# Mutual attention of a two-layer decoder taken two batches at a time, its weights and first loads placed in the stage before it

### What does this kernel compute?

```python
# x: (32, 100, 256); ctx_1024: (32, 361, 256); H = 256
def _L0_xattn_ref(char_emb, subword_emb, ...):          # char_emb = x, subword_emb = ctx_1024
    scores = einsum('bqh,bkh->bqk', linear(char_emb, Wq_c, bq_c), linear(subword_emb, Wk_s, bk_s)) * scale
    char2sub = einsum('bqk,bkh->bqh', softmax(scores), linear(subword_emb, Wv_s, bv_s))
    scores2 = einsum('bqh,bkh->bqk', linear(subword_emb, Wq_s, bq_s), linear(char_emb, Wk_c, bk_c)) * scale
    sub2char = einsum('bqk,bkh->bqh', softmax(scores2), linear(char_emb, Wv_c, bv_c))
    sub2char = _interp_linear(sub2char, 100)             # 361 rows to 100
    gate = sigmoid(concat([char2sub, sub2char]) @ Wg.T + bg)
    return gate * char2sub + (1 - gate) * sub2char

x = _layernorm(x + linear_attention(x))                  # layer 0, all in float32
x = _layernorm(x + _L0_xattn_ref(x, ctx_1024, ...))
x = _layernorm(x + routed_ffn(x))
# layer 1: causal heads, relative cross attention, quantised feed-forward
```

### What was edited?

Two batches share a turn, so the loop has 16 turns where it had 32. The u products, the row projection, the value products and the gate take 200 columns, and the stored tiles behind them are twice as wide; scores, softmax, weighted sums and transposes stay by batch. The row term of the first scores becomes one column, `ps_col`, that goes into the bias of the exponential; that of the second scores is put into the bank by one product of 300 columns ahead of the scores. Weight loads, constants, the first two pairs of context, and the products of the weights (with the bias as a 257th column) move into the linear stage, whose `ps_qk` banks the mutual stage shares. The in-place normalised rows are written later in a turn, and `xn` two turns ahead. The diff, cut to its core:

```diff
+class MutualAhead:
...
+    def load_pair(self, sp, t):
+        D, R, STEP, CH, L = self.D, self.R, self.STEP, self.CH, self.L
+        v, nat = t.parity, self.io["ctx_1024"]
+        for h in range(2):
+            sp.dma_start(self.ctx_nat[:, v, h], bass.AP(nat.tensor, nat[bass.ds(2 * t.i + h, 1)].offset,
+                                                        [[D, R], [STEP * D, CH], [1, D]])).then_inc(self.s_ctx[v], 16)
+        sp.dma_start(self.ctx_T[:, v].rearrange("p b c l -> p (b c) l"),
+                     self.io["ctxT"].rearrange("b (c p) l -> p b c l", p=P)[
+                         :, bass.ds(2 * t.i, 2)].rearrange("p b c l -> p (b c) l")).then_inc(self.s_ctx[v], 16)
+    def load(self, sp):
...
+        for t in range(2):
+            self.load_pair(sp, Turn(t, t, 0))
+        sp.dma_start(self.w_gT[:], io["L0_xattn_WgT"].rearrange("(c p) d -> p c d", p=P)).then_inc(s_w, 16)
+        sp.dma_start(self.interp[:], io["interp"]).then_inc(s_w, 16)
+    def constants(self, pool):
...
+    PAIRS = (("Wq_c", "Wk_s"), ("Wk_c", "Wq_s"))
+
+    def product(self, n, c):
+        x, y = self.PAIRS[n]
+        for o in range(self.KC):
+            self.nc.tensor.matmul(self.banks[:, 2 * n + c, 0:self.D + 1], self.w[x][:, o, c * P:(c + 1) * P],
+                                  self.w_more[y][:, o, :], start=(o == 0), stop=(o == self.KC - 1))
+    def bias_products(self):
...
-def linear_attention(nc, io, keep):
+def linear_attention(nc, io, keep, ahead):
...
+        ps_qk = ahead.banks
         ps_v = m.ps("ps_v", [P, 1, 512])
...
+            ahead.load(sp)
...
+            ahead.constants(pool)
...
 
             def turn(t):
                 b, nxt = t, t + 1
+                at_end = isinstance(t.i, int) and t.i == TURNS - 1
                 if b.within(TURNS):
                     values_and_scores(b)
                 for half in range(2):
+                    if at_end:
+                        if half == 0:
+                            pe.wait_ge(ahead.s_const, ahead.CONST)
+                        ahead.product(0, half)
                     if nxt.within(TURNS):
...
+            ahead.bias_products()
 
         @block.vector
         def _(dve):
...
+        ps_side = [halves(banks[:, n]) for n in range(2)]
+        ps_s1 = banks[:, 2]
+        ps_col = ps_s1[0:S, 400:401]
+        ps_sub = banks[0:R, 3, 0:CH * S].rearrange("p (c s) -> p c s", c=CH)
+        ps_rows = banks[:, 3, 304:304 + N]
+        ps_y, ps_z = halves(ps_x[:, 0]), halves(ps_x[:, 1])
+        ps_xT, ps_gate = halves(ps_v), halves(ps_g)
+        ps_out = ps_v[0:S].rearrange("p (h d) -> p h d", h=2)
...
             def load(t):
             def load(t):
+                sp.wait_ge(s_y, t.i - 1)
+                sp.wait_ge(s_s2, 2 * t.i - 2)
+                ahead.load_pair(sp, t)
+
+            turns(sp, load, 2, 2, NP, NP)
...
+            act.wait_ge(s_mul, 1)
+            nc.scalar.copy(a_w[:, 0], banks[:, 0:2, 0:D + 1]).then_inc(s_mul_sb, 1)
...
             def turn(t):
+                prev, nxt, far = t + -1, t + 1, t + 2
+                if prev.within(NP):
                     dve.wait_ge(s_ge, prev.i + 1)
                     nc.vector.tensor_scalar(gate_e[:], gate_e[:], 1.0, None, ALU.add).then_inc(s_gd, 1)
                     dve.wait_ge(s_gd, prev.i + 1)
                     nc.vector.reciprocal(gate[:], gate_e[:]).then_inc(s_gate, 1)
+                if nxt.within(NP):
+                    for n in range(2):
+                        dve.wait_ge(s_u, 2 * nxt.i + n + 1)
+                        nc.vector.tensor_tensor(u[:, n], ps_side[n], a_b[:, n, :].unsqueeze(2).to_broadcast([P, KC, N]),
+                                                ALU.add).then_inc(s_u_sb, 1)
                     dve.wait_ge(s_rows, nxt.i + 1)
                     nc.vector.tensor_scalar(rows[:], ps_rows, row_b[:], None, ALU.add).then_inc(s_rows_sb, 1)
+                    for h in range(2):
+                        b = 2 * nxt.i + h
+                        nc.vector.tensor_scalar(at(y_nat, b), at(y_nat, b), mean[:, bass.ds(b, 1)],
+                                                rstd[:, bass.ds(b, 1)], ALU.subtract, ALU.mult).then_inc(s_xn_kept, 1)
+                if prev.within(NP):
+                    for h in range(2):
+                        b = 2 * prev.i + h
+                        dve.wait_ge(s_out, 2 * prev.i + 4)
+                        dve.wait_ge(s_xn_kept, b + 1)
+                        nc.vector.tensor_tensor(at(y_nat, b), ps_out[:, h, :], at(y_nat, b), ALU.add).then_inc(s_sum, 1)
+                    for h in range(2):
+                        b = 2 * prev.i + h
+                        dve.wait_ge(s_sum, b + 1)
+                        nc.vector.bn_stats(at(keep["stats"], b), at(y_nat, b)).then_inc(s_stats, 1)
+                if nxt.within(NP):
+                    first_maximum(nxt, 0)
+                    second_maximum(nxt, 0)
+                    first_weights(nxt, 0)
+                if t.within(NP):
+                    dve.wait_ge(s_mixed, t.i + 1)
+                for n in range(2):
+                    if t.within(NP):
+                        dve.wait_ge(s_cs, 2 * t.i + n + 1)
+                        nc.vector.tensor_tensor(cs[:, n * KC:(n + 1) * KC, :], ps_side[n],
+                                                bv[:, n * KC:(n + 1) * KC].unsqueeze(2).to_broadcast([P, KC, N]),
+                                                ALU.add).then_inc(s_cs_sb, 1)
+                    if n == 0 and nxt.within(NP):
+                        second_weights(nxt, 0)
+                if far.within(NP):
+                    if t.within(NP):
+                        dve.wait_ge(s_z, t.i + 1)
+                    normalise(far)
+                if nxt.within(NP):
+                    first_maximum(nxt, 1)
+                    second_maximum(nxt, 1)
+                    first_weights(nxt, 1)
+                    second_weights(nxt, 1)
+
+            turns(dve, turn, -1, 2, NP - 2, NP + 1)
...
+            def weights_turned(t, h):
+                pe.wait_ge(s_p1n, 2 * t.i + h + 1)
+                if h == 1:
+                    pe.wait_ge(s_p1T_sb, 2 * t.i + 1)
...
+            def project(n):
+                pe.wait_ge(s_xT_sb, n.i + 1)
+                for side in range(2):
+                    for c in range(KC):
+                        for k in range(KC):
+                            last = mm(ps_side[side][:, c, :], a_w[:, side, k, c * P:(c + 1) * P], xT[:, k, :], k, KC)
                     last.then_inc(s_u, 1)
+                for k in range(KC):
+                    last = mm(ps_rows, row_w[:, k, :], xT[:, k, :], k, KC)
+                last.then_inc(s_rows, 1)
+
...
+            def scores(n, h):
+                v = n.parity
+                if h == 0:
+                    pe.wait_ge(s_u_sb, 2 * n.i + 2)
+                    pe.wait_ge(s_ctx[v], 48 * n.half + 48)
+                    pe.wait_ge(s_rows_sb, n.i + 1)
+                else:
+                    pe.wait_ge(s_e1, 2 * n.i + 1)
+                for k in range(KC):
+                    mm(ps_s1[0:S, 0:L], u[:, 0, k, here(h)], ctx_T[:, v, h, k, :], k, KC)
+                mm(ps_col, rows[:, here(h)], sel_c[:], 0, 1).then_inc(s_s1, 1)
+                if h == 1:
+                    pe.wait_ge(s_e2, 2 * n.i + 1)
+                mm(ps_sub, sel_r[:], rows[:, here(h)].unsqueeze(1).to_broadcast([P, CH, S]), 0, 2)
+                for c in range(CH):
                     for k in range(KC):
+                        last = mm(ps_sub[:, c, :], ctx_T[:, v, h, k, c * STEP:c * STEP + R], u[:, 1, k, here(h)], k, KC,
+                                  start=False, stop=(c == CH - 1 and k == KC - 1))
+                last.then_inc(s_s2, 1)
+
+            def turn(t):
+                prev, nxt = t + -1, t + 1
+                if nxt.within(NP):
+                    rows_turned(nxt)
+                if t.within(NP):
+                    weights_turned(t, 0)
+                    weights_turned(t, 1)
+                if nxt.within(NP):
+                    project(nxt)
+                if t.within(NP):
+                    sums_y(t)
+                if prev.within(NP):
+                    pe.wait_ge(s_mixed, prev.i + 2)
+                    for h in range(2):
+                        for c in range(KC):
+                            last = nc.tensor.transpose(ps_out[:, h, c * P:(c + 1) * P], mixed[:, c, here(h)], ident[:])
+                        last.then_inc(s_out, 1)
+                if t.within(NP):
+                    sums_z(t)
+                if nxt.within(NP):
+                    scores(nxt, 0)
+                if t.within(NP):
+                    for side, (wn, src, ready) in enumerate((("WvT_s", yT, s_y_sb), ("WvT_c", zT, s_z_sb))):
+                        pe.wait_ge(ready, t.i + 1)
                         for c in range(KC):
                             for k in range(KC):
```

(215 more changed lines are left out.)

288 lines of the change are left out of this document (78 added, 210 removed).

### Where does the old version spend its time?

One profiled execution on the slowest core, in us unless ns is written; L12 is line 12 of the kernel. 1 busy time (PEld: TensorE's weight loads), 2 busy tenths in 40 slices (PEclk: granted clock), 3 DMA queues, 4 the chain that ended last, 5 costly groups with the idle time before them and its releaser, 6 DMA issues. The chain is left out here.

```text
span 2902.7 us, 55677 instructions
## 1 busy us (share of the span) xinstructions
PE 2443.1 (84%) x19216; PEld 1940.2 (67%) x19216; DVE 1547.8 (53%) x2951; ACT 1240.6 (43%) x2780; POOL 616.5 (21%) x723
## 2 busy tenths in 40 slices
PE   8969999996899999939994899999999998496047
PEld 5648888886799999927773566666666666353035
DVE  5844555556411111138993556656666555544875
ACT  2212222221133333316662555555555555435743
POOL 1101111114544444324442111211112111000000
PEclk9979999996799999969996999999999998698569
DMA  2112122216299999930003555555555553111211
GB/s 76 45 52 52 51 55 57 51 41 233 83 339 342 346 346 341 310 107 1 0 0 70 132 119 123 121 126 116 126 127 120 123 121 75 50 68 51 85 57 40
DMA packets 386699, 346.64 MB, mean 119 GB/s; under 512 B 70578, under 2 KB 365004, under 8 KB 384588
## 3 DMA queue, kind: packets, MB, share of 16 engines
q1 hardware_dynamic: 374348, 329.03, 39.7%
q0 software_dynamic: 12288, 16.79, 2.6%
HBM read 258.72 MB, written 87.05 MB: 119 GB/s over the span
## 5 line engine op out<-in xcount | busy, mean ns | idle before, releaser
L1974 ACT COPY rel_probT<-rel_ps_t 121x400 f32<-121x400 f32 x384 | 196.2, 511 | 260.8 <-PE rel_ps_t L2192 260.8
L2192 PE MATMUL rel_ps_t<-rel_ident,rel_prob 100*121 100x100 f32 x1536 | 249.5, 286 | 31.0 <-ACT rel_probT L1974 30.7
L2192 PEld LDWEIGHTS rel_ps_t<-rel_ident,rel_prob 100*121 100x121 f32 x1536 | 197.9, 187 | 105.7 <-ACT rel_probT L1974 76.3
L1986 ACT ACTIVATE rel_prob<-rel_ps_s,rel_nmx 100x361 f32<-100x361 f32 x512 | 264.7, 580 | 5.0 <-DVE rel_nmx L2075 4.9
L1141 PEld LDWEIGHTS moe_ps_h<-moe_xeT,moe_w 128*128 128x128 f32 x2048 | 240.0, 193 | 5.1 <-issue 1.9
L1141 PE MATMUL moe_ps_h<-moe_xeT,moe_w 128*128 128x128 f32 x2048 | 240.6, 276 | 1.3 <-DVE moe_xeT L1306 1.3
L2075 DVE TENSOR_REDUCE rel_nmx<-rel_ps_s 100x2 f32<-100x722 f32 x256 | 232.8, 909 | 8.8
L1141 PE MATMUL moe_ps_y<-moe_w,moe_hT 128*128 128x256 f32 x1024 | 231.5, 379 | 0.0
L2705 PE MATMUL ffd_ps_y<-ffn_w_dT,ffd_oq 128*100 128x256 f32 x384 | 86.3, 386 | 145.6 <-DVE ffd_oq L2650 140.0
L1141 PEld LDWEIGHTS moe_ps_y<-moe_w,moe_hT 128*128 128x128 f32 x1024 | 189.6, 190 | 23.2
L1132 ACT ACTIVATE moe_hT<-moe_ps_h,moe_b 128x128 f32<-128x128 f32 x512 | 142.9, 376 | 140.5 <-PE moe_ps_h L1141 140.1
(11 more groups left out here) (427 smaller groups left out, 5221.9 us busy)
## 6 DMA issues: line engine op xcount, KB each, us to landing
moe_w<-in_L_ffn_w SPq DMA_DIRECT2D x128, 1024.0 KB
rel_scores<-rel_r_ext SPq DMA_DIRECT2D x32, 818.8 KB
rel_r_key<-rel_scores SPq DMA_DIRECT2D x32, 818.8 KB
rel_weights<-rel_prob SPq DMA_DIRECT2D x128, 204.7 KB
rel_by_dist<-rel_weights SPq DMA_DIRECT2D x32, 400.0 KB
mut_ctx_nat<-in_ctx SPq DMA_DIRECT2D x32, 363.0 KB
mut_ctx_T<-in_ctxT SPq DMA_DIRECT2D x32, 361.0 KB
rel_ctx_T<-in_ctxT SPq DMA_DIRECT2D x32, 361.0 KB
```

The source lines that it names most:

```text
L1974: nc.scalar.copy(probT[:, pg % 2, c], ps_pT).then_inc(s_t_sb, 1)
L1986: last = nc.scalar.activation(prob[:, t.parity, slot, :], ps_s[0:S, j, 0:L], ACT.Exp, bias=nmx[:, slot:slot + 1])
L2192: last = nc.tensor.transpose(ps_pT[:, j, :], prob[:, pt.parity, QUAD * pg + j, c * STEP:c * STEP + R], ident[0:S, 0:S])
```

### How fast was the old version?

| what | value |
|---|---|
| median of three runs | 2900.47 us |
| the profiled execution's own time | 2904.39 us |
| its span in the profile | 2902.7 us, mean granted clock 0.916 |
| TensorE matmul busy over the span | 2443.1 us, 84% |
| VectorE busy over the span | 1547.8 us, 53% |
| ScalarE busy over the span | 1240.6 us, 43% |
| linear stage, from 0 to its last row operation | about 175 us |
| mutual stage, first weight load to last statistics | 179.33 to 663.11 us |
| context loads of the mutual stage | 32 + 32, 363.0 and 361.0 KB each |

### What did the forecast say?

TensorE was taken to bound the mutual stage before and after. Loop 93 plus head 23, less 1 for the linear stage and 10 for fill and drain, gave 105, less 2 or 3 for waits: 102 us, so 2798 us, range 2775 to 2830.

### What happened to the run time?

The edit saved 3.9% of the run time.

The kernel takes 2781.32 us (median, 2780.81 to 2784.68) against 2895.65 us for the kernel before on the same chip: ratio 0.9607, 95% interval 0.9587 to 0.9627, or 114 us less. Forecast were 2798 us, 2775 to 2830.

What follows compares the result with a forecast made beforehand.

Steps and rivals of the forecast that it cites:

- Cost of a record: Mutual stage on TensorE: a record of 200 columns should cost 0.17 us in place of 0.225 for two of 100.
- The loop: Mutual stage's full turns: 31 of 13.8 us become 15 of 22.3, 93 us less.
- the work saved: TensorE, per pair: u, value and gate products 10.8 to 8.0 us; row projection saves 0.25, row term 0.8 and 0.35.
- The head: Start of the mutual stage: first rows normalised 1 to 2 us after the stage begins, 23 us less.
- The 1 us charged to the linear stage: Linear stage's last turn: lengthened by 1 us of products moved into it.
- Fill and drain: Mutual stage's ends: filling and draining by pairs, with two softmaxes in a row, costs about 10 us more.
- The deduction for waits: Taken off the summed gain of 105 us: 2 or 3 us for waits between the engines, leaving 102.
- The way to a slower kernel: Mutual loop: VectorE's order makes TensorE wait out softmax and gate chains; 30 us a turn, about 2915 us; chance of slower 0.02.

### Why the prediction held, and where its terms were off

**Main cause.** TensorE bounds this stage before and after (idle 6.2% and 1.9% of its steady part), and the change takes work and waits from it. Issuing the u, row, value and gate products as 100-column instead of 200-column matmuls, all else kept, lengthens the stage by 44.8 us (2821.5 us against 2781.3). Adding the row term by products again costs 17.4 us of it (2800.7 us). The loads and weight products that moved into the stage before bring TensorE's first transposes 24 us nearer to that stage's end, 6.0 us instead of 30.0; with them back at the stage's start the changed kernel took 2814.2 us, 33 more, of which 9 belong to that form, whose last weights queue behind the large context loads. Pairing alone, narrow and with the old kind of head, leaves the stage 31.4 us shorter than before (2867.3 us), and that is TensorE's waiting for VectorE, but for some 2.4 us by which the old kernel's first full turn ran at half clock: the old kernel with its rows normalised a turn ahead gains 17.4 us of the stage, and with a gate that need not wait 30.8 (2.5 of each the same first turn), its turn then 12.95 us where pairing alone takes 12.85 a batch and the old kernel 13.87. The four parts, 44.8 + 17.4 + 24 + 31.4, make 118 us, against 117 us seen in the two traces by the end of the stage. As pairing was measured with the other three undone, the sum tests only that the parts add: in the stage, the two kinds of products cost 62.2 us one by one and 60.7 together.

**Cost of a record: right.** The forecast took 0.17 us for 200 columns from 0.84 ns a column, and 0.1125 us for 100 columns as a floor that is not the columns'. Measured: 0.171 us, and 2.77 us a pair's turn for 52 wide records issued as 104 narrow ones, 0.053 each where 0.225 - 0.17 = 0.055 was forecast. (Its 48 records of 0.17 us are 8.2 us, not the 8.0 written.) The floor goes with the width of the weights; on TensorE's timeline of the kernel before, starts first:

```profile
407.38 0.57 PE L746 MATMUL mut_ps_s<-mut_u,mut_ctx_T 128*121 128x100 f32 x4
407.79 0.37 PE L746 MATMUL mut_ps_s<-mut_rows,mut_sel_r 128*121 128x100 f32 x2
...
409.27 1.06 PE L746 MATMUL mut_ps_cs<-mut_yT,mut_WvT_s 128*128 128x100 f32 x8
...
414.74 0.69 PE L746 MATMUL mut_ps_tz<-mut_interp,mut_p2n 121*100 121x100 f32 x6
415.26 0.94 PE L746 MATMUL mut_ps_u<-mut_xT,mut_a_w 128*128 128x100 f32 x7
```

With 128 weight columns (eight from 409.27 to 410.16) a record takes 0.11 us and with 121 (four to 407.79) 0.10; with 100 (six to 415.26) it takes 0.087, where the columns themselves ask 0.084. The Trainium skill, in "TensorE: Matmul & The Clock Gate", section "LDWEIGHTS (loading the stationary operand)", gives a weight load as the number of weight columns over 1.2 in ns, which makes 107, 101 and 83 ns as an estimate; the spacing of these records agrees with it to within 6%. The floor holds for a run of such records, not for each one: the two one-column records of the row term take 0.11 us together behind a record of 0.305 us.

**The loop: right way, 10 us too small.** This is the term that was mis-sized. Forecast were 31 turns of 13.8 us becoming 15 of 22.3, 93 us less; measured were 13.92 and 21.87, 103 us. Of the 10 us, 6.5 are the new turn. The other 3.6 are the old one, and 2.4 of these luck: its first full turn took 16.3 us, with the granted clock at 0.50 for 5 us of it. The step that was off is the one that counted the old turn as "some 0.85 us of it idle": it took the old waits at their idle time and the rest of the turn as work that stays, so that two batches' waits, 1.7 us, less 0.5 of new ones gave 1.2 us a pair. Pairing alone gave 2.0: its turn takes 25.70 us where two old ones take 27.73. The idle time itself was read rightly. The kernel before waits twice a turn, ahead of the gate and ahead of the row transposes:

```profile
411.89 2.03 PE L746 MATMUL mut_ps_g<-mut_cs,mut_WgT 128*128 128x100 f32 x16 [0.45 <-DVE mut_cs L725]
414.19 0.39 PE L784 MATMUL mut_ps_yy<-mut_ident,mut_xn 100*128 100x100 f32 x2 [0.28 <-DVE mut_xn L693]
...
428.20 0.39 PE L784 MATMUL mut_ps_yy<-mut_ident,mut_xn 100*128 100x100 f32 x2 [0.56 <-DVE mut_xn L693]
```

That is 0.45 us and, turn by turn, 0.28 or 0.56, together 0.87 on average. But each wait costs more than its idle time, as the last matmuls ahead of it run out with nothing behind them, which the trace counts as busy: the output transposes last 0.38 us, and a gate that need not wait starts 0.21 us after them, a waiting one 0.38 + 0.45 = 0.83. With both waits taken out of the old kernel, and 0.23 us of idle time come back, 0.64 us less idle time made the turn 0.92 us shorter (13.87 to 12.95), 0.28 more than the idle time. So of the 21.8 us put down as a pair's work, some 0.5 us was waiting too.

In the other direction the work saved was put too high, 4.2 us a pair where 3.9 were measured, and hid part of this. The wide records save 2.77 us instead of 3.05, and the row term 1.08 instead of 1.15: as a column it saves 0.98 where 0.8 was forecast (0.60 us a batch become 0.11), but spread over 300 columns only 0.1 where 0.35 was (the three old products took 0.63 us a batch, the one new takes 0.58).

**The head: right.** 23 us forecast; TensorE's first transposes come 30.0 us after the linear stage's last statistics before and 6.0 us after, 24 us less. The 1 us charged to the linear stage was not there: its last turn, from one set of statistics to the last, is 25 us in both traces, since the products fall where TensorE waits for the row divisions or has nothing left to do. They are also cheaper there. Eight records took 3.75 us at the start of the old stage, where TensorE had just stood idle and the granted clock was 0.50 (190.8 to 194.4 us), and take 1.90 us in the linear stage, with one column more each and the granted clock at 1.00:

```profile
171.45 1.90 PE L260 MATMUL mut_banks<-mut_Wq_s,mut_Wk_c 128*128 128x257 f32 x8
```

The old head's length hangs on when that clock rises: the same code took 26.9 us in the old kernel with its rows a turn ahead and 26.6 in the one with the gate on a fixed tile too, its second group of eight 1.97 us long in both where it took 3.76. So the 24 us hold for this pair of traces and are some 21 against those.

**Fill and drain: right.** 10 us forecast, 2.3 + 9.1 = 11.4 us measured.

**The deduction for waits** of 2 or 3 us from the sum was not needed, since 22.3 us a turn already had them. Of the 15 us between the 102 forecast and the 117 seen by the end of the stage, the loop is 10, this deduction 3, head and linear stage together 3 (1 of them an earlier end of the linear stage, which is there as well with the extra work taken out of it and stays unexplained), and fill and drain take 1 back. The medians differ by 114 us: the two traces are single executions, and that of the kernel before, 2904.4 us, lies above its median. So of the 17 us between the 2798 forecast and the 2781 measured, 5 are the starting point, 2900.5 in place of 2895.7.

**The way to a slower kernel** (VectorE's fixed order holding TensorE up in each turn) did not appear: in steady turns no VectorE wait is left on TensorE, and VectorE is busy 163 of 250 us. Value products, then 3.2 us of scores, then the gate leave the store of the values time to finish.

### What carries over to other kernels?

Where weights change with each matmul, a narrow moving operand costs the weight load, not its columns: price narrow products at the records' spacing, and widen until the columns bind (with 128 weight columns here at some 130 columns, an estimate from 0.11 us and 0.84 ns a column). A wait on the bounding engine costs more than its idle time; put an independent product group of the length of the other engine's chain in front of it. Loads that a stage needs first are issued in the stage before, and ahead of the large ones that can come later.

### What did the runs show of the hardware beyond that?

After TensorE had stood idle behind the linear stage, its granted clock was 0.50 through the first eight weight products' records in every run whose products stand at the mutual stage's start. In the kernel before it was still 0.50 in the next group of eight, 3.76 us; in the old kernel with the rows a turn ahead it was 1.00 there, 1.97 us. In the kernel before it fell to 0.50 once more, from 217.5 to 222.9 us, after TensorE had been busy for 0.57 of 3.5 us; the run with the rows ahead kept 1.00 in that turn. Together these are 5 us between the two traces, and no run tells whether they come with the edit or with the execution.

A wait costs TensorE 0.13 to 0.17 us over its idle time, by the distance between the starts on either side of it: ahead of the gate 0.45 us of idle time went and 0.62 us were gained (0.83 to 0.21), ahead of the row transposes 0.28 and 0.43 (2.30 to 1.87), and the pair's turn has 0.42 us of idle time where 0.59 us are lost.

Code behind the stage that no run changed took between 2223.3 us (the old kernel with rows a turn ahead and the gate on a fixed tile) and 2239.6 us (before) from the stage's last statistics to the end. Most of the difference lies in the relative cross attention: from the first transposes of its weights to the first product of the feed-forward 916.8 us before, 910.0 after the change, 906.1 in the old kernel with rows a turn ahead and 901.7 in the one with the gate on a fixed tile, whose values differ. Nothing here says why; differences of under 10 us in total time are therefore read from the stage, not from the whole.
